# Six buffers of probabilities and a new order of items in a kernel of two cross-attention layers

## What was changed

`probs` grows from four buffers of 4 KB a partition to six. The scratch that the program reserves for dynamic DMA transfers is set to 8192 instead of its default. The prologue (everything ahead of step 0) and all 128 steps get a new order; what is computed is the same. By count of the letters that TensorE executes, the values stand in 109 separate blocks before (94 of one step, 13 of two, 2 of three) and in 100 after (78 of one, 19 of two, 2 of three, 1 of four). The four warm-up matmuls `z` within the prologue are gone, and one of its two `G` has moved into step 0.

```diff
-PROBS = 4
+PROBS = 6
...
-PROLOGUE = "CWVWflyzGlsCeftlttztszesttttuszttuttttttPfuTmMfttyutttuuGtIIE"
+PROLOGUE = "WVCWflyseflClttttesusttttsutttutttttPTfyumMfttttuGtIIE"
 PATTERN = (
-    "ttbatt uatb utAtba bttaAtpp PpAbAtapT tabtqgm pabMtt pbtatBtpq",
-    "btatp LtcbtHHa takkb tbattp bttPTappktBt abmpk batptMI Uattb",
...
-    "twtbatpw tbatptc tbLtawwt battpp PtbtapTt batpmt btapM tbattpt",
-    "tbap attbptc atLb bttia dppPbaTMti aptbot ampb tbtaoStpp",
...
-    "bta ttbatpcMtL bta btptPTia apbJ Mbpmia abpd abp",
-    "abpp bca pbaKp pab bpa pabpLJK adbp ba",
+    "buaGtt abtt utba btttutAattp PpAAbtaAtpptT tabqgm Mbatt btBppptaq",
+    "abttp tcbHta takbL aBtpkb btttPaTppkttH bampk aMtbtpIt ab",
...
+    "twdtbatpw tbtatpc bttawwt abttp PtTbtaLpt batpmt bpa tttbMatpp",
+    "attbp tatLbptc bat bttaPi idMppbatT atpobt bamp ttboaStpp",
...
+    "tba ttbpatptcMtL ab tbptaPT baJ Mibpma abppp bap",
+    "abdK pibca pbap ab pab ppLabJK dbpap ab",
 )
...
-    nc = bass.Bass("TRN2", target_bir_lowering=False)
+    nc = bass.Bass("TRN2", target_bir_lowering=False, dynamic_dma_scratch_size=8192)
```

More of the change, by code:

```diff
@@ L60 @@
 TAIL_VALUES = 2
-PROLOGUE = "CWVWflyzGlsCeftlttztszesttttuszttuttttttPfuTmMfttyutttuuGtIIE"
+PROLOGUE = "WVCWflyseflClttttesusttttsutttutttttPTfyumMfttttuGtIIE"
 PATTERN = (
-    "ttbatt uatb utAtba bttaAtpp PpAbAtapT tabtqgm pabMtt pbtatBtpq",
-    "btatp LtcbtHHa takkb tbattp bttPTappktBt abmpk batptMI Uattb",
[L67 to L71, removed]
-    "twtbatpw tbatptc tbLtawwt battpp PtbtapTt batpmt btapM tbattpt",
-    "tbap attbptc atLb bttia dppPbaTMti aptbot ampb tbtaoStpp",
[L74 to L78, removed]
-    "bta ttbatpcMtL bta btptPTia apbJ Mbpmia abpd abp",
-    "abpp bca pbaKp pab bpa pabpLJK adbp ba",
+    "buaGtt abtt utba btttutAattp PpAAbtaAtpptT tabqgm Mbatt btBppptaq",
+    "abttp tcbHta takbL aBtpkb btttPaTppkttH bampk aMtbtpIt ab",
+    "tBUptbta LtpUbta tpabttkhckk ktbtPJapt bTta pdtbMaitppm bat tpabK",
+    "tBtpttabp bttUapct attbp taUtbpD PbTLtaDp bttam pabMtLt bttappt",
+    "tadb btptact pbatMtt tbPaEpip ibtappT tbatoo SmbtapRp btta",
+    "baL NtRbtttapp bttatStc ba ppbtPTappN tbMttampx xaXbp tabttqq",
+    "Lbap bYtpttaZcttwpp ba ttatbtpt PTabwtJt bapmwMitK abtp ttpwtba",
+    "twdtbatpw tbtatpc bttawwt abttp PtTbtaLpt batpmt bpa tttbMatpp",
+    "attbp tatLbptc bat bttaPi idMppbatT atpobt bamp ttboaStpp",
+    "batN apb ttattpbc tRtSatRb tPapbtTLNt bZapppptxx MtXbma ttbtaLqq",
+    "abpY pbttactp ab tbptat thMPJpbTtati bppmat tabtp Dtbtapt",
+    "tbta Ktbpdatp ctbtap tbLatpD tbPtTapt btapm tbaMtp tbtat",
+    "ptabp bttacp tbtatp tiabLp PtTbtap bJdttamp btatpt tMabtp",
+    "ttKbap bttOap cbaLt ttpab oPotbaTtp btatmp btta pttabpp",
+    "tba ttbpatptcMtL ab tbptaPT baJ Mibpma abppp bap",
+    "abdK pibca pbap ab pab ppLabJK dbpap ab",
 )
```

## The program it belongs to

```python
# B=8 (one per core), 512 queries, 1024 keys, D=256, 16 heads of 16
def layer0(query, kv):
    Q, K, V = (t @ W.T + b for t, W, b in ((query, Wq, bq), (kv, Wk, bk), (kv, Wv, bv)))
    attn = softmax(Q @ K.T / 4)                 # per head, 512 x 1024
    x = (attn @ V) @ W_o.T + b_o + query
    return (x - mean(x)) / sqrt(var(x) + 1e-5) * gamma + beta

def layer1(x, context):
    xn = layer_norm(x, gamma, beta)
    q, k, v = xn @ bit_quant(Wq).T + bq, context @ bit_quant(Wk).T + bk, context @ bit_quant(Wv).T + bv
    probs = softmax(q @ k.T / 4)
    return x + (probs @ v) @ bit_quant(Wo).T + bo

out = layer1(layer0(x, ctx), ctx)
```

## The kernel as it stood

| | before |
|---|---|
| times, us | 265.67, 270.77 (median 268.22) |
| profiled execution: time of the run, us | 264.0 |
| its span, slowest core (all: 257.2 to 262.4), us | 262.4 |
| PE busy | 242.2 us, 92% |
| VectorE (DVE) busy | 193.8 us, 74% |
| ScalarE (ACT) busy | 179.7 us, 68% |
| GpSimd (POOL) busy | 88.7 us, 34% |
| granted TensorE clock, 0 to 25 us / 25 to 250 us | 0.86 / 0.96 to 1.00 |
| PE busy in the last 12.4 us | 6.7 us |
| software-driven DMA queue | 528 packets, 1.25 MB, 1.6% of 16 engines |

### Profiler output for the unedited kernel

One profiled execution on the slowest core, in us unless ns is written; L12 is line 12 of the kernel. 1 busy time (PEld: TensorE's weight loads), 2 busy tenths in 40 slices (PEclk: granted clock), 3 DMA queues, 4 the chain that ended last, 5 costly groups with the idle time before them and its releaser, 6 DMA issues.

```text
span 262.4 us, 7551 instructions; the slowest of 8 cores (257.2 to 262.4 us)
## 1 busy us (share of the span) xinstructions
PE 242.2 (92%) x2126; PEld 145.4 (55%) x2126; DVE 193.8 (74%) x372; ACT 179.7 (68%) x363; POOL 88.7 (34%) x103
## 2 busy tenths in 40 slices
PE   7989998999899989998998999987999999999983
PEld 7746566566565535554564655544555455655441
DVE  5547768686878969995966899887799999884004
ACT  2424248988778847679686687588758788779850
POOL 1299389379265992150301000251200500100110
PEclk9977999999999979999998899999999999999999
DMA  6718249503774800000401000000400101010101
GB/s 124 247 30 213 70 92 219 119 16 85 209 160 84 190 16 20 5 11 5 136 10 15 22 4 22 4 12 8 134 5 12 25 12 25 14 42 17 30 13 40
DMA packets 11658, 16.51 MB, mean 63 GB/s; under 512 B 3124, under 2 KB 8564, under 8 KB 11620
## 3 DMA queue, kind: packets, MB, share of 16 engines
q1 hardware_dynamic: 10648, 14.44, 22.6%
q0 software_dynamic: 528, 1.25, 1.6%
q10 hardware_dynamic: 444, 0.34, 0.7%
HBM read 4.79 MB, written 0.52 MB: 20 GB/s over the span
## 4 chain that ended last, share of the span: by engine, by line
PE 64%; DMA 7%; SPq 7%; issue 7%; POOL 5%; DVE 4%; ACT 4%; ACTq 1%; DVEq 0%; POOLq 0%
PE po L801 21%; PE ps L778 15%; PE ring L673 14%; DMA cols<-col_consts 4%; PE ps L631 4%; DMA q_stack<-strip 3%; PE ring L649 3%; SPq L520 2%; PE ring L639 2%; SPq L474 2%; SPq L472 1%; ACT probs L963 1%; DVE negmax L1031 1%; PE ring L681 1%; PE ring L631 1%
## 5 line engine op out<-in xcount | busy, mean ns | idle before, releaser
L1031 DVE TENSOR_REDUCE negmax<-ring 128x1 f32<-128x512 f32 x256 | 160.8, 683 | 30.5 <-PE ring L673 29.4
L963 ACT ACTIVATE probs<-ps 128x512 f32<-128x512 f32 x256 | 137.2, 598 | 35.1 <-PE ps L778 31.3
L778 PE MATMUL ps<-q_stack,k_stack 64*128 64x256 f32 x512 | 90.1, 311 | 6.8 <-DMA q_stack<-strip 3.6
L673 PE MATMUL ring<-k_stack,q_stack 64*128 64x512 f32 x256 | 87.2, 462 | 1.1 <-DVE negmax L1031 0.7
L778 PEld LDWEIGHTS ps<-q_stack,k_stack 64*128 64x128 f32 x512 | 62.9, 187 | 35.7 <-issue 33.5
L801 PE MATMUL po<-probs,vx 128*32 128x256 f32 x768 | 59.5, 396 | 0.5 <-ACT o_raw L935 0.2
L673 PEld LDWEIGHTS ring<-k_stack,q_stack 64*128 64x128 f32 x256 | 40.8, 189 | 27.7 <-issue 25.7
L1214 POOL TENSOR_TENSOR attn<-attn,dens 128x128 f32<-128x128 f32 (+1 forms) x16 | 7.1, 457 | 102.7 <-DMA dens<-strip 75.9
L801 PEld LDWEIGHTS po<-probs,vx 128*32 128x32 f32 x768 | 17.1, 109 | 18.1 <-issue 9.6
L801 PE MATMUL po<-probs,k_split 128*32 128x256 f32 x256 | 19.8, 389 | 0.3 <-ACT o_raw L935 0.2
L807 PE MATMUL po<-ones 128*128 128x128 f32 x60 | 10.3, 337 | 1.5 <-DVE ones L1093 1.5
(11 more groups left out here) (128 smaller groups left out, 218.1 us busy)
## 6 DMA issues: line engine op xcount, KB each, us to landing
k_stack<-k_split SPq DMA_DIRECT2D x12, 256.0 KB, 4.6
k_stack<-k_split_next SPq DMA_DIRECT2D x9, 256.0 KB, 4.2
q_stack<-q_split SPq DMA_DIRECT2D x9, 128.0 KB, 2.4
probs<-ctxT SPq DMA_DIRECT2D x2, 512.0 KB, 7.6
attn<-o_raw SPq DMA_DIRECT2D x15, 64.0 KB, 2.0
q_stack<-q_split POOLq DMA_DIRECT2D x6, 128.0 KB, 2.7
dens<-strip SPq DMA_DIRECT2D x5, 128.0 KB
y<-w_rest SPq DMA_DIRECT2D x2, 256.0 KB, 6.7
```

The costliest lines, as they stand in the source:

```text
L673: mm = nc.tensor.matmul(dst, q_stack[lane, 2 * g + j, at:at + P], k_stack[l][lane, 2 * g + j, BANK * kh:BANK * kh + BANK], start=True, sto ...
L778: mm = nc.tensor.matmul(ps[:, n % SCORE_BANKS, HQ * j:HQ * j + HQ], k_stack[l][lane, 2 * g + j, P * kb:P * kb + P], q_stack[lane, 2 * g + ...
L963: nc.scalar.activation(probs[:, s % PROBS, BANK * i:BANK * i + BANK], ps[:, n % SCORE_BANKS, :], ACT.Exp, scale=SCALE).then_inc(probs_read ...
L1031: nc.vector.tensor_reduce(negmax[:, G % 2, qb, i, j, kh:kh + 1], src, AX.X, ALU.max, negate=True).then_inc(vector_emptied, 1)
```

## Measured

New time over old: 0.9766, so faster.

The kernel after the change takes 259.52 us (median of 11 runs, 258.5 to 262.78). The kernel before, measured again beside it, takes 266.37 us. The ratio is 0.9766, with a 95% interval of 0.973 to 0.9801: 2.3% faster, or 6.2 us on 266.37. Executions in which one die was over 1% longer than the other at a lower clock, or that were over 1.5% above the fastest of their kernel, are left out of every ratio; the only profile of the kernel with the buffers alone is of such an execution.

A forecast was written before the change was run, and what follows sets the result against it. The prediction took TensorE to bound the kernel; 2 us from gathered values, 1 us from waits and 0.5 us from warm-ups summed to -3.5 us, from near 266 to 262.5 us, range 257.5 to 268 us.

The forecast's parts named there:

- TensorE bounds the kernel: Whole kernel: TensorE busy 242.2 of 262.4 us; ScalarE's exponentials idle 31.3 us for scores, not held up by four buffers.
- two more buffers by themselves: Buffers of probabilities, four to six: claimed to save next to nothing alone, only buying freedom in the order.
- the smaller scratch zero: Halved scratch: given zero, as its queue moves 1.25 MB in 1.6% of the DMA engines' time.
- the freedom to let values trail further: Order of the steps: two more buffers let values trail their exponentials further; no separate size given.
- 2 us for nine blocks of values saved: Values on TensorE: 109 blocks become 100, 0.28 us per merge, 2.5 us for nine, counted as 2 us for overlap.
- 0.5 us for the four warm-ups: Prologue: four warm-up matmuls disappear, roughly 0.34 us apiece, 1.3 us at most, partly in idle time; 0.5 us saved.
- 1 us for waits: TensorE's score matmuls: the new order can shorten 6.5 us of waits but make others; 1 us saved.
- The two waits it named: TensorE's score matmuls: 3.6 us for the DMA placing maxima, 2.9 us for ScalarE to empty a score bank.
- the sum, "-3.5 us": Whole kernel: savings from gathered values, shorter waits and dropped warm-ups, taking about 266 us to 262.5 us.
- its three terms: On TensorE: gathered values 2 us, shorter score-matmul waits 1 us, four dropped prologue warm-ups 0.5 us.
- Its rival: Reordered prologue and steps, fewer fillers at clock 0.86: misplaced maxima double 6.5 us of waits, near 270 us; 0.08 slower by over 2%.

## Afterwards

### Why the prediction was right in direction, and what it missed

The main cause of the measured 6.2 us is the new order. With the new order alone, without the two extra buffers and the smaller scratch, the kernel took 260.05 us, ratio 0.9755 against 0.9766 for the whole change. The order acts in two ways, and the recorded span and clock of every core tell them apart. First, every core is shorter at the same clock, by about 3.4 us: cores with a mean granted clock of 0.975 to 0.980 took 260.7 us before (37 of them) and 257.4 us after (13), and those at 0.981 to 0.987 took 259.7 us (39) and 256.3 us (21). Second, the clock falls less often: its mean over all cores and executions went from 0.972 to 0.988. The slowest core took 265.0 us at 0.959 over 18 executions before and 258.2 us at 0.978 over 11 after. At about 1.5 us for 0.01 of clock, as the cores of either kernel show, the 0.019 are worth about 3 us. So the clock makes somewhat under half of the gain and the work at the same clock somewhat over half. Both shares are estimates; the prediction had only the second.

Most of the clock's share comes from 44 of the 128 steps, 48 to 91. With new words only there the kernel took 261.58 us (0.9867), its slowest core at a clock of 0.976. With new words everywhere else it took 266.7 us (1.0049), its slowest core at 0.960, which is what the kernel before had beside it. In those steps lie two places, near 140 and 170 us, where TensorE ran thin and its clock then fell from 2.4 to 1.2 GHz for 3.4 to 13.7 us on some cores: on 16 of 32 and 15 of 32 profiled cores with the old words, on none of 32 with the new ones. That the new words end the falls is shown by putting them in and taking them out. That the thin spots are what makes the clock fall is argued from where the falls lie: no run thinned TensorE's work there and changed nothing else.

Point by point:

- The prediction said that TensorE bounds the kernel and that the exponentials were not held up by their buffers. Right: exponentials waited 30.5 us for scores after, 31.3 us before, and the new order did as well with four buffers.
- It said that two more buffers by themselves would save next to nothing, and it gave the smaller scratch zero. They saved nothing, but the two together were not neutral either: with the old order the kernel took 269.85 us with them, 1.6% more than without. With the new order they made no difference.
- It gave the freedom to let values trail further as the worth of the buffers. That missed: the new order ran at 260.05 us without them.
- It counted 2 us for nine blocks of values saved. On core 1, at full clock in both executions up to the tail, the values' matmuls took 58.2 + 19.8 = 78.0 us before and 56.8 + 19.4 = 76.2 us after, 1.8 us less, as sized.
- It counted 0.5 us for the four warm-ups out of a bound of 1.3 us. On core 1 their line went from 10.1 to 8.8 us, 1.3 us less busy time. How much of it the span got isn't known.
- It counted 1 us for waits. The two waits it named went from 6.5 to 4.6 us on the slowest cores, and on core 1 from 2.9 + 2.7 = 5.6 us to 1.7 + 1.4 = 3.1 us, so the term was under-sized. Other waits of TensorE grew: all of them together went from 15.7 to 13.8 us on core 1, 1.9 us less.
- The step that failed is the sum, "-3.5 us" from savings of matmul and wait time on one core. As a saving at the same clock it is close to the 3.4 us measured, though its three terms were not each of the right size. It left out that the order also changes how often TensorE's clock falls, that eight cores run and that the slowest counts. So it came out at 262.5 us where 259.52 us was measured, and the about 3 us that it missed are the clock's. The time lay within its range of 257.5 to 268 us, but nothing in the prediction had put it there for this reason, and it held a change within 2% for twice as likely as one over 2%, which is what came (2.3%).
- Its rival feared that thinner filling of the prologue would double the waits, at a clock that was low there already. It is the only place where the clock came up. Waits went down, and three of eight cores had a low stretch in the first 32 us before and two after.

Why neither place alone showed against the kernel before: with only steps 48 to 56 new the kernel took 266.65 us (0.9994) with the clock low from 168 us on for 13.7 us on five cores, and with only steps 57 to 127 new 265.57 us (0.9955) with it low near 140 us on six. A core that escapes one place may fall at the other, and the slowest of eight mostly is one that fell somewhere. But both kernels also had the six buffers and the smaller scratch, which cost 1.6% with the old order. Against the old order with these (269.85 us on the same chip) they are 3.2 and 4.3 us faster, so each stretch pays by itself, and the buffers hid it. With four buffers neither stretch was tried. The other 1.0% (0.9766 / 0.9867 = 0.990) came from the order outside steps 48 to 91, once they were new. It is work at the same clock: at 0.975 to 0.980 the cores took 259.1 us with only those steps new and 257.4 us with all, while the slowest core's clock was 0.976 and 0.978. The clock's third place near 94 us, where it fell on 17 of 40 cores with the old steps 8 to 47 and on 3 of 24 with the new ones, can therefore explain little of it.

The wait near 140 us has a plain origin in the trace, though the exchange of the two letters wasn't tried by itself: in step 53 SyncE's transfer that spreads denominators stood ahead of the one that places the next maxima, and it waited for another transfer first. Maxima went out at 132.25 us before and at 130.32 us after, and TensorE's wait of 1.2 us is gone. What thinned the work near 170 us wasn't traced to one letter. There, before, TensorE waited twice for an exponential (0.87 and 0.29 us on core 1) and once for the layer norm (0.86 us); after, it waited once for each (0.7 and 0.7 us). The thinnest window of 5 us near it on core 5 holds 3.83 us of work before and 4.36 us after.

### What to carry to other kernels

Look at every core's granted clock before summing up savings. On a kernel of several cores with one metric, the slowest core is mostly one whose clock fell, and a change can act on how often that happens as much as on the work. Compare cores at the same clock to see the saving in work (here 3.4 us), and the mean clocks for the rest (0.972 and 0.988). When only a stretch of a change is tried, compare it with the kernel that has everything else the same: new words in steps 48 to 56 were worth nothing against the kernel before (0.9994) and 3.2 us against the old order with the same buffers. In a queue that issues in order, put the transfer that the bottleneck waits for ahead of one that has to wait itself.

### What the hardware showed that I hadn't expected

The same program at the same spot kept its clock on some cores and lost it on others: with a window of 3.84 busy of 5 us core 1 stayed at 2.4 GHz and with 3.83 us core 5 of the same execution went to 1.2 GHz for 10.2 us. No single wait of TensorE ahead of the falls near 140 and 170 us in the kernel before was longer than 1.2 us. A window at half clock reads as 5.00 of 5.00 us busy, with 26 matmuls in it.
